# A vision-transformer tower: one loop for the pseudo-inverse on TensorE, column sums in its column halves, and dummy matmuls in five pauses

### What is the reference?

```python
def moore_penrose_iter_pinv(x, iters=6):
    abs_x = jnp.abs(x)
    col = abs_x.sum(axis=-1)
    row = abs_x.sum(axis=-2)
    z = jnp.swapaxes(x, -1, -2) / (jnp.max(col) * jnp.max(row))
    I = jnp.eye(x.shape[-1], dtype=x.dtype)
    for _ in range(iters):
        xz = x @ z
        z = 0.25 * z @ (13.0 * I - xz @ (15.0 * I - xz @ (7.0 * I - xz)))
    return z

h = patches(x) @ W + b + pos                      # 36 patches and a class token, 192 features
attn2_inv = moore_penrose_iter_pinv(softmax(q @ k.T))
h = h + (attn1 @ (attn2_inv @ (attn3 @ v))) @ w_proj.T + b_proj       # on layernorm(h), 12 heads
h = h + ffn(layernorm(h))                         # attention, then 8 experts (768 wide), gelu, top 2
```

### What does the change do?

The column sums of a pair of batches go to output rows 0 to 63 and 64 to 127 of the bank, one group in each half. PE_ORDER puts the seventh and eighth pair's sums elsewhere and the last pair's ahead of the last Gram product. All four own_u products come ahead of the iterations, and all six iterations are one loop over the four images. The largest-sum product moves to another bank. Five places get dummies: after the first transpose, ahead of steps 3, 9 and 12 of the second tile, and ahead of the fifth hidden unit.

```diff
@@ -87,7 +87,9 @@
 WARM_UP = 7
-FILL = {(0, 3): 11, (0, 9): 8}
+FILL = {(0, 3): 11, (1, 3): 5, (0, 9): 8, (1, 9): 4, (1, 12): 3}
+GELU_FILL = 6
+
 LATE = [(0, 11), (1, 11), (1, 12)]
 EPS = 1e-5
@@ -127,9 +129,9 @@
 UNIT0 = [sum(BATCH_UNITS[:b]) for b in range(len(BATCHES))]
 OWN_UNITS = OWN * NU
-SUM_ROWS = HU * len(BATCHES)
+PAIRS = len(BATCHES) // NG
+SUM_ROWS = 64 + HU * PAIRS
 SUM_COLS = max(BATCH_UNITS) * S
-FIRST_SUM, LAST_SUM = 0, len(BATCHES) - 1
 C_ID = 0
@@ -140,7 +142,7 @@
 C_HALF = C_ONE + 128
 C_STACK = C_HALF + 1
 C_SEL = C_STACK + 64
-C_COLS = C_SEL + 2 * SUM_ROWS - HU
+C_COLS = C_SEL + 64 + HU * (PAIRS - 1)
 def build(nc, pat_own, pat_oth, w_tok, pos, b_tok, consts, wqk1, wv1, wproj1, bproj1, wqk2, bq2, bk2, wv2, bv2,
@@ -226,7 +228,7 @@
         shift_eye = cst[0:HP, C_SHIFT:C_SHIFT + S]
         wcol = cst[0:R, C_W:C_W + 1]
-        sel = [cst[0:R, C_SEL + SUM_ROWS - (b + 1) * HU:C_SEL + 2 * SUM_ROWS - (b + 1) * HU] for b in range(len(BATCHES))]
+        sel = [cst[0:R, C_SEL + HU * (PAIRS - 1 - i):C_SEL + HU * (PAIRS - 1 - i) + 64] for i in range(PAIRS)]
         head = [cst[:, C_HEAD + h:C_HEAD + h + 1] for h in range(HU)]
         minus_half = cst[:, C_HALF:C_HALF + 1]
         stack = cst[:, C_STACK:C_STACK + 64]
@@ -277,7 +279,7 @@
         u_bank = [qk_bank[0], qk_bank[1], sc_bank[1], cs_bank]
         inv_bank = [bank[0], bank[1], bank[4], bank[5]]
-        spread_max = bank[6]
+        spread_max = bank[4][:, 256:512]
         chain_bank = [bank[0:4], bank[4:8]]
         def at2_bank(t, s):
@@ -374,8 +376,8 @@
-        PE_ORDER = ("E0 E1 E2 T0 E3 T1 Q0 T2 E4 T3 S0 Q1 E5 M0 M1 S1 T4 E6 S2 T5 M2 M3 Q2 E7 M4 M5 S3 T6 E8 S4 T7 M6 M7 "
-                    "Q3 E9 S5 T8 M8 M9 S6 T9 M10 M11 Q4 A0 M12 A1 M13 S7 A2 A3 V0 S8 V1 G0 G1 M14 M15 M16 M17 G2 G3").split()
+        PE_ORDER = ("E0 E1 E2 T0 W8 E3 T1 Q0 T2 E4 T3 S0 Q1 E5 M0 S1 T4 E6 S2 T5 M1 Q2 E7 M2 S3 T6 E8 S4 T7 M3 "
+                    "Q3 E9 S5 T8 M4 S6 T9 M5 Q4 A0 A1 M6 S7 A2 A3 V0 S8 V1 M7 G0 G1 G2 M8 G3").split()
         DVE_ORDER = ("F0 F1 B0 F2 B1 F3 B2 B3 F4 S0 S1 B4 N0 N1 F5 S2 S3 B5 N2 N3 F6 S4 S5 B6 N4 N5 F7 S6 S7 B7 N6 N7 F8 S8 S9 "
                      "B8 N8 N9 F9 S10 S11 B9 N10 N11 S12 S13 A0 N12 N13 S14 S15 N14 N15 S16 S17 N16 N17 G0 G1").split()
@@ -386,10 +388,7 @@
         POOL_ORDER = "R2 R3 R4 C0 N0 N1 R5 N2 N3 R6 N4 N5 R7 N6 N7 R8 N8 N9 R9 N10 N11 N12 N13 N14 N15 N16 N17".split()
-        LAG = 1
-        SEQUENCE = []
-        for k in range(2 * ITERS + LAG):
-            SEQUENCE += [("I", t, k - t * LAG) for t in range(OT) if 0 <= k - t * LAG < 2 * ITERS]
+        SEQUENCE = [("I", t, k) for k in range(2 * ITERS) for t in range(OT)]
         for k in range(11):
             SEQUENCE += [("C", 0, k), ("C", 1, k)]
@@ -564,12 +563,14 @@
                                   kt[:, g, key_image(img + i), :, :].rearrange("p k n -> p (k n)"), start=True, stop=True)
                     last.then_inc(sc_ps, 1)
-            def sums(b):
-
-                pe.wait_ge(en_done, b + 1)
-                n = BATCH_UNITS[b]
-                mm(cs_bank[0:SUM_ROWS, 0:n * S], sel[b], ex[:, UNIT0[b]:UNIT0[b] + n, :].rearrange("p u n -> p (u n)"),
-                   start=(b == FIRST_SUM), stop=(b == LAST_SUM)).then_inc(cs_ps, 1)
+            def sums(pair):
+
+                pe.wait_ge(en_done, NG * (pair + 1))
+                for g, rows in enumerate(HALF_ROWS):
+                    b = NG * pair + g
+                    n = BATCH_UNITS[b]
+                    mm(cs_bank[rows, 0:n * S], sel[pair], ex[:, UNIT0[b]:UNIT0[b] + n, :].rearrange("p u n -> p (u n)"),
+                       start=(pair == 0), stop=(pair == PAIRS - 1)).then_inc(cs_ps, 1)
             def own_at(s):
@@ -623,7 +624,7 @@
                               start=True, stop=True)
                 last.then_inc(u_ps, 1)
-            run(PE_ORDER, {"E": embed, "T": turn, "Q": qk, "S": scores, "M": sums, "A": own_at, "G": own_gram, "V": own_v})
+            run(PE_ORDER, {"W": lambda n: keep_busy(cs_bank, n), "E": embed, "T": turn, "Q": qk, "S": scores, "M": sums, "A": own_at, "G": own_gram, "V": own_v})
             pe.wait_ge(at_sb, OWN)
@@ -634,7 +635,7 @@
             mm(spread_max[:, 0:2 * R], ones[0:R, :], diag[:, :, :].rearrange("p a n -> p (a n)"), start=True, stop=True)\
                 .then_inc(spread_ps, 1)
-            for i in range(2):
+            for i in range(OWN):
                 own_u(i)
             def taken(sem_, n):
@@ -785,6 +786,8 @@
                     e, f = j // FC, j % FC
                     if j == 0:
                         pe.wait_ge(w1_in, 16 * E)
+                    if j == 4:
+                        keep_busy(y_bank, GELU_FILL)
                     if j == FIRST_BLOCK + 4:
                         pe.wait_ge(cb_sb0, 1)
@@ -815,25 +818,15 @@
                             if c == KC - 1:
                                 last.then_inc(down_done, 1)
-            def both(step, t):
-                for s in images_of(t):
-                    step(s)
-
-            both(square, 0)
-            own_u(2)
-            both(multiply, 0)
-            both(square, 1)
-            own_u(3)
-            with nc.Fori(1, ITERS, 1, engines=[pe.engine], hint_back_edge=False):
-                both(square, 0)
-                both(multiply, 1)
-                both(multiply, 0)
-                both(square, 1)
-            both(multiply, 1)
+            with nc.Fori(0, ITERS, 1, engines=[pe.engine]):
+                for s in range(OWN):
+                    square(s)
+                for s in range(OWN):
+                    multiply(s)
             def busy_chain(t, k):
-                keep_busy(bank[3], FILL.get((t, k), 0))
+                keep_busy(y_bank if k > 9 else bank[3], FILL.get((t, k), 0))
                 chain(t, k)
             run_sequence(lambda t, k: None, busy_chain)
```

More of the change, by code:

```diff
@@ L1344 @@
         rows = slice(h * S, (h + 1) * S)
-        consts[rows, C_SEL + SUM_ROWS - HU + h] = 1
-        consts[h * S + S - 1, C_SEL + SUM_ROWS - HU + h] = PADS
+        consts[rows, C_SEL + HU * (PAIRS - 1) + h] = 1
+        consts[h * S + S - 1, C_SEL + HU * (PAIRS - 1) + h] = PADS
         consts[h * S + S - 1, C_W] = ROOT
```

### What does the profiler show before the change?

The page is one execution under the profiler, slowest core; times in us unless marked ns, Lnnn a source line. Parts: engine busy times, 40 slices in busy tenths (PEclk is TensorE's granted clock), DMA queues, the critical chain, the costliest instruction groups (busy, mean ns, idle before and its releaser), DMA issues. The chain is left out here.

```text
span 198.1 us, 6326 instructions; the slowest of 8 cores (188.5 to 198.1 us)
## 1 busy us (share of the span) xinstructions
PE 178.9 (90%) x2700; PEld 155.4 (78%) x2700; DVE 96.3 (49%) x339; ACT 73.5 (37%) x201; POOL 48.6 (25%) x97
## 2 busy tenths in 40 slices
PE   7576999999998999998699997999969899999992
PEld 6355898789795786797699887967867799999991
DVE  0044274947949478565455634580452343333321
ACT  2000764382364672122043324424155424344321
POOL 8043151421522215043346507000320000000000
PEclk9999999999999999969799999556985999999999
DMA  4999999991000000000000069843000000000000
GB/s 97 243 272 337 265 244 335 303 313 47 0 2 0 3 0 7 0 7 3 0 0 3 0 188 273 255 111 129 3 3 2 0 3 2 3 0 3 3 0 23
DMA packets 8029, 17.25 MB, mean 87 GB/s; under 512 B 1724, under 2 KB 4296, under 8 KB 8008
## 3 DMA queue, kind: packets, MB, share of 16 engines
q1 hardware_dynamic: 7892, 16.90, 29.6%
q10 hardware_dynamic: 116, 0.06, 0.1%
HBM read 16.84 MB, written 0.11 MB: 86 GB/s over the span
## 5 line engine op out<-in xcount | busy, mean ns | idle before, releaser
L975 ACT ACTIVATE ht_sb<-ps,b1t_sb 128x148 f32<-128x148 f32 x48 | 15.7, 381 | 21.8 <-PE ps L797 18.8
L797 PE MATMUL ps<-xm_sb,w1t_sb 64*128 64x148 f32 x288 | 23.4, 317 | 0.5 <-ACT ht_sb L975 0.5
L1216 DVE TENSOR_TENSOR ht_sb<-ht_sb,cb_sb 128x148 f32<-128x148 f32 x48 | 13.3, 311 | 20.0 <-ACT ht_sb L975 19.7
L797 PEld LDWEIGHTS ps<-xm_sb,w1t_sb 64*128 64x128 f32 x288 | 21.1, 207 | 2.2 <-issue 1.4
L813 PE MATMUL ps<-ht_sb,w2t_sb 128*64 128x148 f32 x288 | 19.9, 291 | 0.0
L1281 POOL TENSOR_TENSOR v_sb<-x_sb,cst_sb 128x228 f32<-128x228 f32 x24 | 14.5, 628 | 19.5 <-PE ps L648 19.5
L515 PE MATMUL ps<-wtok_sb,pt_oth_sb 128*126 128x192 f32 x96 | 17.1, 328 | 1.9 <-DMA pt_oth_sb<-pat_oth 1.6
L813 PEld LDWEIGHTS ps<-ht_sb,w2t_sb 128*64 128x64 f32 x288 | 17.9, 137 | 0.9 <-issue 0.9
L1247 POOL TENSOR_TENSOR ex_sb<-ex_sb,rz_sb 114x304 f32<-114x304 f32 (+1 forms) x18 | 11.5, 640 | 26.6 <-DVE rz_sb L1039 26.6
L515 PEld LDWEIGHTS ps<-wtok_sb,pt_oth_sb 128*126 128x126 f32 x96 | 15.6, 188 | 2.5 <-DMA pt_oth_sb<-pat_oth 2.4
L648 PE MATMUL ps<-x_sb 64*38 64x38 f32 x576 | 14.7, 208 | 2.3 <-issue 1.6
(11 more groups left out here) (161 smaller groups left out, 285.9 us busy)
## 6 DMA issues: line engine op xcount, KB each, us to landing
w1t_sb<-w SPq DMA_DIRECT2D x8, 576.0 KB, 10.2
w2t_sb<-w SPq DMA_DIRECT2D x8, 576.0 KB, 5.7
pt_oth_sb<-pat_oth SPq DMA_DIRECT2D x8, 378.0 KB, 10.1
wqk_sb<-wqk SPq DMA_DIRECT2D x4, 192.0 KB, 8.2
wtok_sb<-w_tok SPq DMA_DIRECT2D x3, 192.0 KB, 3.7
pickt_sb<-pick SPq DMA_DIRECT2D x1, 512.0 KB
wv_sb<-wv SPq DMA_DIRECT2D x4, 72.0 KB
wproj_sb<-wproj SPq DMA_DIRECT2D x1, 288.0 KB
```

The costliest lines, as they stand in the source:

```text
L797: last = mm(h_bank[hidden_bank(j + i)][:, 0:MC], w1t[rows, e, f // 2, c, :], xm[rows, c, :], start=(c == 0), stop=(c == KC - 1))
L975: nc.scalar.activation(ht[:, j % RING, :], h_bank[hidden_bank(j)][:, 0:MC], ACT.Gelu, bias=b1t[:, e, f:f + 1])\
L1216: VE.tensor_tensor(ht[:, j % RING, :], ht[:, j % RING, :], cb[:, j // FC, :], ALU.mult).then_inc(hc_done, 1)
```

### What were the times without the change?

| | before |
|---|---|
| time, median of 3 runs | 200.52 us (198.46 to 201.14) |
| time of the profiled execution | 199.9 us |
| span of the slowest core in it (core 4) | 198.1 us |
| TensorE matmul busy | 178.9 us, 90% |
| TensorE weight load busy | 155.4 us, 78% |
| VectorE, ScalarE, GpSimd busy | 96.3, 73.5, 48.6 us |

### Did it help?

Change in run time: -4.1%.

The changed kernel takes 191.59 us, median of 4 runs (191.24 to 192.94), against 200.31 us for the kernel before. The ratio is 0.9589 with a 95% interval of 0.9507 to 0.9671: faster by over 2%.

A forecast was written before the change was run, and what follows sets the result against it. The prediction took TensorE, busy for 90% of the span, as the bound, with lost clock costing up to 9.6 us. 200.5 - 2.5 - 1.5 - 4.0 + 0.5 = 192.5, stated as 193.0 us, range 189.0 to 197.5.

The forecast's parts named there:

- The clock term: Pauses of 1.05 and 0.98 us filled with dummies: fewer clock drops on the slowest core, 4 of 9.6 us gained.
- the 0.5 us for late dummies: Cost set against the gains: dummy matmuls that run late add 0.5 us.
- The term of the sums: First stage: column sums paired on two column halves take 4.0 instead of 8.0 us if halves overlap; 2.5 us counted.
- a risk in the softmax chain: First stage held by softmax, or halves not overlapping, and clock falling anyway: 201 us, no change; 0.19 for within 2%.
- The term of the loop: Iterations: 72 straight-line matmuls dropped, two products hidden in the scale factor's wait, one fetch pause gone; 1.5 us gained.
- the first fetch pause: Fetch pauses of the loop: the first, 0.68 us, goes; the second, 1.64 us at the first return to the top, stays.

### Why was the prediction right in its range, and where its terms missed?

The prediction said 193.0 us, with a range of 189.0 to 197.5 us; measured were 191.59 us. Its terms were 2.5 us for the sums, 1.5 us for the loop, 4.0 us for the clock and 0.5 us against it for late dummies. The total came out near, since the sums gave nothing and the dummies gave far more than their term: errors of opposite sign that happened to cancel.

**The main cause: pauses of about a microsecond let TensorE's clock fall, and dummies in them keep it up.** With the new dummies alone, and neither the new loop nor the new sums, the kernel took 191.58 us against 199.64 us; with the whole change it took 191.59 us. Before, TensorE waited 1.05 us for the second tile's normalized rows, and some 2 us later the granted clock fell to 0.50, that is to 1.2 of 2.4 GHz, for 10 to 14 us on six of eight cores. With five dummies in that pause, and no other edit, the stretch from the second tile's queries to the router took 18.0 us on all eight cores instead of up to 23.7 us, and the kernel 195.37 instead of 199.76 us; it took 18.0 us on all cores of all six kernels that had these dummies. Not the whole 8.1 us is of this cause: 2 to 2.5 us of it come from the loop, as told below.

**The clock term was too small: 4.0 us, where one stretch alone gave 5.7 us.** The prediction took less than half of the 9.6 us between the slowest core and the one at full clock, as falls at the loop's start might stay. It didn't go through the stretches behind the pauses one by one: from the second tile's queries to the router the slowest core took 23.66 us and the undisturbed one 17.99 us, and to the first product with w2 14.50 against 12.95 us. That alone was 7.2 us on this core. All dummies together took the kernel before to 191.58 us. On its slowest core 5.7 us of this lie in the stretch to the router (23.66 to 17.98 us) and 2.5 us in the loop (30.21 to 27.71 us). The loop's part is only in part the clock's: one core fell in the loop instead of five, but cores at full clock too took 27.2 to 27.7 us, where the one at full clock before took 28.2 us.

The later dummies, ahead of step 9 and among the hidden units, gave less. In the three kernels without them a fall behind the router stood on 17 of 24 cores (on seven of eight in the one with only the pause of 1.05 us filled), in the five kernels with them on 7 of 40. One costs up to 1.5 us. So they make such a fall rarer and don't rule it out. Dummies cost nothing that shows: the stretch up to the second tile's queries is 7.33 us with them and 7.34 us without, so the 0.5 us for late dummies was not seen.

The Trainium skill, "TensorE: Matmul & The Clock Gate", section "Part 1: The HAM clock gate (the "warmup" mystery)", says that the throttled clock is the default and that activity releases it; the traces agree, with 0.50 in windows behind pauses and 1.00 where dummies filled them.

**The term of the sums, 2.5 us, failed.** With the sums as before, and the new loop and all dummies, the kernel took 191.17 us, so the new sums gave nothing. The halves do overlap: a pair of 304 columns takes 0.73 us instead of about 1.3 us, and in the changed kernel the stretch from the values to the spread of the largest sums is 0.9 us shorter on every core. On a core without a fall the values end at 74.7 us instead of 75.8 us. These 2.0 us are near the term, so the work was priced well. But one call for the pair waits for the later batch; TensorE then idles 1.81 us at once, where two waits of 0.43 and 0.32 us had a sum between them. Over the three kernels with this pause the clock fell there on 19 of 24 cores, over the five others, the one with dummies in it among them, on none of 40. The slowest core had its values 3.8 us later than the fastest (78.41 against 74.65 us), of which 0.7 us were there before the pause ended (62.64 against 61.97 us): about 3 us went to the clock and ate the gain. With seven more dummies in that pause the values ended at 75.0 us at the latest instead of 78.4 us, and the kernel took 188.36 us, 3.2 us under the changed one; a part of that is a shorter loop (25.9 instead of 27.3 us by the mean over cores). The prediction had seen a risk in the softmax chain, but as work held back, not as a pause that costs clock.

**The term of the loop, 1.5 us, was no single quantity.** Beside the dummies, the new loop was worth 0.4 us (191.58 to 191.17 us, less than these medians can tell). Its own time depends on the code ahead of it. The new loop took 26.1 to 27.8 us with the eight dummies behind the first transpose, of which a part is a clock that fell behind the pause of 1.41 us at the end of the first pass, and 24.7 to 25.0 us without them. The old loop went the other way: 27.9 to 30.4 us without them, 27.2 to 27.7 us with them. So without the first dummies the new loop is worth over 3 us (28.2 us on the undisturbed core of the kernel before, against at most 25.1 us), and with them almost nothing. Around the old loop there are two or three pauses without a releaser on a core, and with the first dummies two (one on a single core); around the new loop there are two with them and one without; with seven dummies more, in the pause of 1.81 us, there is mostly one, and the loop took 25.4 to 26.7 us. That the first fetch pause would go and the second stay was not borne out: both stayed, 0.41 and 1.41 us on the slowest core. The 72 straight-line products that the prediction drops are those ahead of the loop; 24 more went behind it. The new loop also leaves out the argument hint_back_edge=False of the old one, and no run has the one without the other, so how much of the difference between the loops is due to it stays open.

The Trainium skill, "Runtime: NRT & Kernel Launch", section "Instruction fetch mechanics", says that instructions are streamed in blocks, and that a taken branch whose target is outside of what is held must wait for a fetch by DMA. The traces agree as far as they go: there are instruction packets of 16 KB, all 117 pauses without a releaser around the loops of eight kernels end 1.2 to 1.6 us behind the end of one, and in the changed kernel, core 7, there is none from 90.4 to 109.7 us, while the loop repeats. Where in a block the loop began was not varied by itself.

The effects don't add: dummies alone give 8.1 us, loop and sums alone 4.2 us (195.47 against 199.64 us), both 8.7 us. One reason is the loop, whose gain of over 3 us the first dummies take back; the other is that the slowest of eight cores sets the time.

### What carries over to other kernels?

Before counting saved work, look at every core's clock by stretches, and price each fall as the difference between a core that fell and one that didn't, stage by stage; then fill the pause ahead of it with work that ends when the data comes. When two waits are merged into one, count the longest single pause that results, not the sum of the work. When code ahead of a loop changes, even by dummies, read the loop's first two passes again, and don't book what they gain or lose to the dummies' own purpose.

### What was not expected of the hardware?

- Eight dummy matmuls at 14 us changed the time of a loop at 85 us: the new loop took 26.1 to 27.8 us instead of 24.7 to 25.0 us, the old one 27.2 to 27.7 us instead of 27.9 to 30.4 us. The pauses that moved end 1.2 to 1.6 us behind a packet of 16 KB of instructions, so the place of the code is the likely cause.
- Pauses as short as 0.97 to 1.05 us stood ahead of falls, on most cores but not on all: after the same 1.05 us, six of eight cores fell in the kernel before and five of eight in the changed kernel without new dummies.
- In one core of the kernel with the pause of 1.81 us filled, the clock fell at about 79 us with no pause in the 17 us ahead of it; that core was the slowest, 187.3 us against 183.5 to 186.6 us. Its cause stays open.
